# A decoder layer on one core: the remainder of x and the FFN's bias on GpSimd, and new orders on all engines

## The chip, the cores and the metric

One core of a Trainium2 chip runs the whole program. The metric is device time in microseconds (us); lower is better. The kernel before takes 1016.76 us, the median of three runs (1013.44 to 1016.9). One further execution was recorded by the hardware profiler, and all rows below are of that one.

## The reference

The input x has 128 sequences of 64 positions with 128 features in fp32; a context of the same shape goes into the second block. The layer is three residual blocks, each behind a layer norm without weights:

```python
x = x + self_attention(layernorm(x))           # 16 heads of 64, rotary embedding, causal mask, no biases
x = x + cross_attention(layernorm(x), ctx)     # 16 heads of 8, biases bq, bk, bv, bo
w = (weights >= 0) * 2 - 1                     # signs
x = x + clip(layernorm(x) @ w.T * scale + bias, -100, 100)
```

## The kernel before

A tile is 128 rows, that is two sequences, so there are NT = 64 tiles. The work on a tile is cut into stages 0 to 9. The kernel is a software pipeline: in step s an operation of stage k works on tile s + 1 - k, so about nine tiles are under way at once. Each of the five engines (PE for TensorE, DVE for VectorE, ACT for ScalarE, POOL for GpSimd, SP for SyncE) has a function `step` with its operations in an order written out by hand, and executes it strictly in order; between engines there are only semaphores (`wait_ge`, `then_inc`). The stage numbers are per engine, so an operation's place is given by its engine's order and its stage together. `run` (L208) writes steps 1 to 9 out, runs steps 10 to 61 in a loop of two steps a round, and writes steps 62 to 71 out. An operation marked `if not t.looped` waits in the written-out steps alone, since in the loop another wait implies it.

For one tile the work is, in the order of its data: statistics of x on VectorE (`bn_stats`, `bn_aggr`, `nmean`), the root on GpSimd (`root`, L753), `shift` and `xn` on ScalarE, the transpose of xn on PE, and copies of it by ScalarE: `xnT` (fp32) and `xnT_hi` (the part that the format fp32r holds). VectorE computes the remainder `xnT_lo` = xnT - xnT_hi from PSUM (L634). PE projects q and k with fp32 (`projection_t`, L334) and v with three fp32r products of the high and low parts (`projection`, L340 to L342). VectorE multiplies q and k by the rotary tables (L627); SyncE swaps the halves of the sine parts by four DMAs each (`swap`), and GpSimd adds (`qT`, `kT`, L789 and L797). Then follow the causal masks and scores on PE (L349, L359), maximum, subtraction and sum on VectorE, exp on ScalarE, `probs` on GpSimd, transposes of probs, attend (L368), the copy `oT` (L544), the out-projection (L375), x1, a second norm, the cross attention of the same form (L383 cross scores, L392 cross attend; L449 and L474 project the context), x2, a third norm, the FFN's one matmul (L431), its bias on VectorE from PSUM (`f_biased`, L682), clip and residual sum on GpSimd, and the store.

The cross-attention bias is added early on GpSimd: `x1_bo` = x1 + bo (L782), a tensor_tensor of 128x128 from SBUF.

PSUM is shared: three slots of two banks and two single banks, each with a list of its uses in cyclic order, for example

```python
        in_slot0 = [(6, a_cpT), (6, a_coT), (3, a_pT), (3, a_oT)]
        in_slot1 = [(2, a_v), (1, d_q), (2, d_sub)]
```

An entry is a stage and the semaphore that tells that this use has been read out. Before PE writes a use it waits (`read_out`, L234) until the use before it in the list, of whichever tile, has been read out.

SyncE's step is: load x_res, swap k, swap q, then the context's load, which waits for `t_cv` (the context's value projection on PE), the store of y, and the load of x two tiles ahead.

Of the kernel before, what the change touches and what calls it, by code (L numbers as in the profile page):

```python
# [32 lines left out]
def decoder_layer(nc, x, ctx_t, w_q, w_k, w_v_in, w_o, c_wq, c_wk, c_wv, c_wo, c_bq, c_bk, c_bv,  # L33
                  c_bo, f_w, f_scale, f_bias, ident_in, mask_in, rope_in, group_in, out):
    NT = x.shape[0] // P
    LAST_STAGE = 9
# [3 lines left out]
    with ExitStack() as ctx:  # L40
# [3 lines left out]
        def sem(name):  # L44
# [91 lines left out]
        x2nT = sb("x2nT", [P, P])  # L136
        f_biased = sb("f_biased", [P, D])
# [27 lines left out]
        a_cpT, a_coT, a_x2T, a_cq, a_ck, a_cv = map(sem, ["a_cpT", "a_coT", "a_x2T", "a_cq", "a_ck", "a_cv"])  # L165
# [4 lines left out]
        d_xlo, d_qsin, d_q, d_ksin, d_k, d_max, d_sub, d_sum, d_inv, d_x1 = map(  # L170
            sem, ["d_xlo", "d_qsin", "d_q", "d_ksin", "d_k", "d_max", "d_sub", "d_sum", "d_inv", "d_x1"])
        d_cmax, d_csub, d_csum, d_cinv, d_x2, d_ffn = map(
            sem, ["d_cmax", "d_csub", "d_csum", "d_cinv", "d_x2", "d_ffn"])
# [3 lines left out]
        g_q, g_k, g_x1bo, g_probs, g_cprobs, g_clipped, g_y = map(  # L177
            sem, ["g_q", "g_k", "g_x1bo", "g_probs", "g_cprobs", "g_clipped", "g_y"])
# [39 lines left out]
        C_PROBS_T, C_ATTEND, PROBS_T, ATTEND = range(4)  # L218
        in_slot0 = [(6, a_cpT), (6, a_coT), (3, a_pT), (3, a_oT)]
        c_probs_t_psum = c_attend_psum = probs_t_psum = attend_psum = slot[0]  # L220
        V, Q, SCORES = range(3)
        in_slot1 = [(2, a_v), (1, d_q), (2, d_sub)]
        v_psum = q_psum = scores_psum = slot[1]
        K, C_SCORES = range(2)
        in_slot2 = [(1, d_k), (4, d_csub)]
        k_psum = c_scores_psum = slot[2]
        X2_T, FFN, C_K, C_V, C_OUT = range(5)
        in_bank0 = [(8, a_x2T), (8, d_ffn), (4, a_ck), (5, a_cv), (6, d_x2)]
        x2_psum = ffn_psum = c_k_psum = c_v_psum = c_out_psum = bank[0]
        OUT, X1_T, C_Q, X_T = range(4)  # L230
        in_bank1 = [(4, d_x1), (4, a_x1T), (4, a_cq), (0, d_xlo)]
        out_psum = x1_psum = c_q_psum = x_psum = bank[1]
# [36 lines left out]
        def _(sp):  # L269
# [17 lines left out]
            def step(s):  # L287
                tx = Tile(s.base, s.off + 2)
                t2, t3, t4, t9 = (s.tile(stage) for stage in (2, 3, 4, 9))
                if t4.exists():  # L290
                    sp.dma_start(x_res[t4.par][:], x[bass.ds(t4.n * P, P), :]).then_inc(res_loaded[t4.par], 16)
                if t3.exists():
                    sp.wait_ge(d_ksin, t3.n + 1)
                    sp.sem_inc(s_to_k)
                    swap(k_swap, k_sin, k_swapped)
                if t2.exists():
                    sp.wait_ge(d_qsin, t2.n + 1)
                    if not t2.looped:
                        if t2.exists(1):
                            sp.wait_ge(g_q, t2.n)  # L300
                    sp.sem_inc(s_to_q)
                    swap(q_swap, q_sin, q_swapped)
                if t4.exists():
                    if t4.exists(2):
                        sp.wait_ge(t_cv, t4.n - 1)
                    sp.sem_inc(s_to_c)
                    sp.dma_start(ctxT[t4.par][:], ctx_t[:, bass.ds(t4.n * P, P)]).then_inc(ctx_loaded[t4.par], 16)
                if t9.exists():
                    sp.wait_ge(g_y, t9.n + 1)
                    sp.dma_start(out[bass.ds(t9.n * P, P), :], y[t9.par][:]).then_inc(y_stored[t9.par], 16)  # L310
# [16 lines left out]
        def _(pe):  # L327
# [74 lines left out]
            def step(s):  # L402
                t0, t1, t2, t3, t4, t5, t6, t8 = (s.tile(stage) for stage in (0, 1, 2, 3, 4, 5, 6, 8))
                if t2.exists():
                    pe.wait_ge(*read_out(in_slot1, V, s))
                    if not t2.exists(1):
                        pe.wait_ge(dve_setup, 1)
                    projection(v_psum, t2).then_inc(t_v, 1)
                if t8.exists():
                    if not t8.looped:  # L410
                        pe.wait_ge(*read_out(in_bank0, X2_T, s))
                    pe.wait_ge(a_xn[2], t8.n + 1)
                    transpose(x2_psum[:, 0:P], x2n[:], ident[:]).then_inc(t_x2T, 1)
                if t4.exists():
                    pe.wait_ge(*read_out(in_bank1, OUT, s))
                    if not t4.exists(1):
                        pe.wait_ge(rest_in, ALL_REST)
                    pe.wait_ge(a_oT, t4.n + 1)
                    out_proj(t4).then_inc(t_out, 1)
                if t6.exists():  # L420
                    if not t6.looped:
                        pe.wait_ge(*read_out(in_slot0, C_PROBS_T, s))
                    pe.wait_ge(g_cprobs, t6.n + 1)
                    transposes(c_probs_t_psum, cprobs[:].rearrange("p h k -> p (h k)")).then_inc(t_cpT, 1)
                if t8.exists():
                    if not t8.looped:
                        pe.wait_ge(*read_out(in_bank0, FFN, s))
                    if not t8.exists(1):
                        pe.wait_ge(dve_setup, 2)
                    pe.wait_ge(a_x2T, t8.n + 1)  # L430
                    mm(ffn_psum[:, 0:D], x2nT[:], fw[:], start=True, stop=True).then_inc(t_ffn, 1)  # L431
                if t1.exists():
                    pe.wait_ge(*read_out(in_slot1, Q, s))
                    if not t1.looped:
                        pe.wait_ge(a_xT, t1.n + 1)
                    if not t1.exists(1):
                        pe.wait_ge(w_in[0], 16)
                    projection_t(q_psum, w_qk[0], xnT[t1.par]).then_inc(t_q, 1)
                if t1.exists():
                    pe.wait_ge(*read_out(in_slot2, K, s))  # L440
                    if not t1.exists(1):
                        pe.wait_ge(w_in[1], 16)
                    projection_t(k_psum, w_qk[1], xnT[t1.par]).then_inc(t_k, 1)
                if t4.exists():
                    pe.wait_ge(*read_out(in_bank0, C_K, s))
                    if not t4.exists(1):
                        pe.wait_ge(rest_in, ALL_REST)
                    pe.wait_ge(ctx_loaded[t4.par], t4.landed)
                    mm(c_k_psum[:, 0:P], cwk[:], ctxT[t4.par][:], start=True, stop=True).then_inc(t_ck, 1)  # L449
                if t4.exists():  # L450
                    if not t4.looped:
                        pe.wait_ge(*read_out(in_bank1, X1_T, s))
                    pe.wait_ge(a_xn[1], t4.n + 1)
                    transpose(x1_psum[:, 0:P], x1n[:], ident[:]).then_inc(t_x1T, 1)
                if t6.exists():
                    if not t6.looped:
                        pe.wait_ge(*read_out(in_slot0, C_ATTEND, s))
                        pe.wait_ge(a_cpT, t6.n + 1)
                    pe.sem_inc(t_to_co)
                    cross_attend().then_inc(t_co, 1)  # L460
                if t2.exists():
                    pe.wait_ge(*read_out(in_slot1, SCORES, s))
                    if not t2.exists(1):
                        pe.wait_ge(act_setup, 2)
                    if not t2.looped:
                        pe.wait_ge(g_k, t2.n + 1)
# [3 lines left out]
                if t5.exists():  # L470
                    pe.wait_ge(*read_out(in_bank0, C_V, s))
                    if not t5.exists(1):
                        pe.wait_ge(rest_in, ALL_REST)
                    mm(c_v_psum[:, 0:D], ctxT[t5.par][:], cwv[:].rearrange("p a c -> p (a c)"),  # L474
                       start=True, stop=True).then_inc(t_cv, 1)
                if t4.exists():
                    if not t4.looped:
                        pe.wait_ge(*read_out(in_bank1, C_Q, s))
                    pe.wait_ge(a_x1T, t4.n + 1)
                    mm(c_q_psum[:, 0:P], cwq[:], x1nT[:], start=True, stop=True).then_inc(t_cq, 1)  # L480
                if t3.exists():
                    pe.wait_ge(*read_out(in_slot0, PROBS_T, s))
                    pe.wait_ge(g_probs, t3.n + 1)
                    transposes(probs_t_psum, probs[:].rearrange("p h k -> p (h k)")).then_inc(t_pT, 1)
                if t0.exists():
                    pe.wait_ge(*read_out(in_bank1, X_T, s))
                    pe.wait_ge(a_xn[0], t0.n + 1)
# [377 lines left out]
```

## Time and profile before

| | |
|---|---|
| median of 3 runs | 1016.76 us |
| profiled execution, own time | 1019.85 us |
| profiled execution, span (first to last instruction) | 1018.1 us |
| mean granted TensorE clock | 0.982 |
| PE busy | 959.4 us (94%) |
| VectorE busy | 885.8 us (87%) |
| GpSimd busy | 750.0 us (74%) |
| ScalarE busy | 690.3 us (68%) |

Busy time is the union of an engine's instructions. Matmuls overlap each other, so the mean length of one is more than the distance to the next; where one PE group starts behind another is the better measure of what it costs. The chain of waits follows the end of the run back: at each point it names the instruction that held up what came after. "issue" in it is time in which an engine waited for nothing that the profile shows.

### The profile page before, as it was taken

To read this page: it belongs to the slowest core of one execution; us is meant where nothing else is said; L and a number is where in the kernel's file an instruction comes from. 1 tells how busy PE (TensorE), PEld (TensorE's weight loads), DVE (VectorE), ACT (ScalarE), POOL (GpSimd) and SP (SyncE) were. 2 spreads that over 40 slices of the span, in tenths; PEclk is the share of its full clock that TensorE was granted. 3 is DMA by queue.
4 is the path that set the end of the run, shared out by engine and by line. 5 is a ranking of instruction groups with operands and counts; after the bars stand their busy time and mean duration, and the time that the engine had idled before them with its cause. 6 is when DMAs were issued, how large, how long until landed. Compare 5 with 4: busy or idle time off the path is not lost.

```text
span 1018.1 us, 45812 instructions
## 1 busy us (share of the span) xinstructions
PE 959.4 (94%) x18882; PEld 854.6 (84%) x18882; DVE 885.8 (87%) x1604; ACT 690.3 (68%) x1478; POOL 750.0 (74%) x839
## 2 busy tenths in 40 slices
PE   2689999999999999999999999999999999999885
PEld 2578888888898898889888988898898889888764
DVE  1779888899999999999999999999999999999753
ACT  1246667677777777777776777777777777776663
POOL 0466767777887878787778877887878787877744
PEclk9899999999999999999999999999999999999986
DMA  3434334334334433433343334333433433343200
GB/s 117 112 80 101 80 77 98 76 88 103 77 84 96 96 82 80 103 90 85 82 103 82 88 88 103 79 86 94 98 81 80 103 92 83 82 103 84 67 15 14
DMA packets 64396, 87.36 MB, mean 86 GB/s; under 512 B 13536, under 2 KB 47456, under 8 KB 64352
## 3 DMA queue, kind: packets, MB, share of 16 engines
q1 hardware_dynamic: 64352, 86.73, 35.7%
q8 instruction: 33, 0.54, 0.2%
q14 instruction: 11, 0.09, 0.0%
HBM read 15.37 MB, written 4.19 MB: 19 GB/s over the span
## 4 chain that ended last, share of the span: by engine, by line
PE 82%; POOL 4%; SPq 4%; DMA 4%; issue 2%; ACT 2%; DVE 1%; POOLq 0%; ACTq 0%; DVEq 0%
PE slot L334 19%; PE bank L375 10%; PE slot L399 10%; PE slot L368 6%; PE slot L383 6%; PE slot L359 6%; PE slot L392 5%; PE slot L340 4%; PE bank L474 3%; PE slot L341 3%; PE slot L342 3%; DMA k_swap<-k_sin 2%; POOL kT L797 2%; PE slot L349 2%; PE bank L493 1%
## 5 line engine op out<-in xcount | busy, mean ns | idle before, releaser
L334 PE MATMUL slot<-xnT,w_qk 128*128 128x128 f32 x2048 | 242.1, 277 | 9.1 <-ACT xnT_hi L541 6.9
L334 PEld LDWEIGHTS slot<-xnT,w_qk 128*128 128x128 f32 x2048 | 236.5, 194 | 10.5 <-issue 7.1
L797 POOL TENSOR_TENSOR kT<-k_cos,k_swap 128x1024 f32<-128x1024 f32 x64 | 151.4, 2366 | 114.2 <-DMA k_swap<-k_sin 114.2
L789 POOL TENSOR_TENSOR qT<-q_cos,q_swap 128x1024 f32<-128x1024 f32 x64 | 151.2, 2363 | 82.6 <-DMA q_swap<-q_sin 79.1
L375 PE MATMUL bank<-wo,oT 128*128 128x128 f32 x1024 | 124.9, 275 | 1.9 <-ACT oT L544 1.9
L375 PEld LDWEIGHTS bank<-wo,oT 128*128 128x128 f32 x1024 | 119.6, 192 | 8.0 <-issue 2.2
L792 POOL TENSOR_TENSOR cprobs<-cexps,cinv 128x1024 f32<-128x1024 f32 x64 | 122.0, 1906 | 0.5 <-DVE cinv L719 0.5
L768 POOL TENSOR_TENSOR probs<-exps,pinv 128x1024 f32<-128x1024 f32 x64 | 121.8, 1903 | 0.0
L756 POOL TENSOR_TENSOR rstd<-veps,neg_half 128x1 f32<-128x1 f32 x192 | 105.3, 548 | 15.1
L584 ACT ACTIVATE ck_j<-bank,cbk_j,jmask 128x128 f32<-128x128 f32 x256 | 96.1, 455 | 17.7 <-PE bank L449 17.0
L570 ACT ACTIVATE shift<-nmean,rstd 128x1 f32<-128x1 f32 x64 | 18.9, 295 | 123.4 <-POOL rstd L756 123.3
L544 ACT COPY oT<-slot 128x1024 f32<-128x1024 f32 x64 | 65.0, 1015 | 51.5 <-PE slot L368 51.5
L627 DVE TENSOR_TENSOR q_sin<-slot,rope_s 128x1024 f32<-128x1024 f32 x64 | 78.3, 1224 | 21.6 <-PE slot L334 21.6
L368 PEld LDWEIGHTS slot<-pT,v 64*64 64x64 f32 x4096 | 65.9, 134 | 25.8 <-issue 25.7
L722 DVE TENSOR_REDUCE pmax<-slot 128x16 f32<-128x1024 f32 x64 | 74.8, 1169 | 13.0 <-PE slot L359 13.0
L566 ACT COPY cpT<-slot 128x1024 f32<-128x1024 f32 x64 | 64.8, 1012 | 26.4 <-PE slot L399 26.1
L534 ACT COPY pT<-slot 128x1024 f32<-128x1024 f32 x64 | 64.8, 1012 | 23.3 <-PE slot L399 23.1
L643 DVE TENSOR_REDUCE psum_<-exps 128x16 f32<-128x1024 f32 x64 | 77.0, 1203 | 3.7 <-ACT exps L548 3.4
L736 DVE TENSOR_REDUCE cmax<-slot 128x16 f32<-128x1024 f32 x64 | 77.3, 1207 | 1.3 <-PE slot L383 1.3
L627 DVE TENSOR_TENSOR k_sin<-slot,rope_s 128x1024 f32<-128x1024 f32 x64 | 77.7, 1214 | 0.4 <-PE slot L334 0.4
L627 DVE TENSOR_TENSOR k_cos<-slot,rope_c 128x1024 f32<-128x1024 f32 x64 | 77.7, 1213 | 0.3 <-POOL kT L797 0.3
L688 DVE TENSOR_REDUCE csum<-cexps 128x16 f32<-128x1024 f32 x64 | 77.4, 1209 | 0.6 <-ACT cexps L563 0.6
(91 smaller groups left out, 2300.9 us busy)
## 6 DMA issues: line engine op xcount, KB each, us to landing
q_swap<-q_sin SPq DMA_DIRECT2D x256, 128.0 KB
k_swap<-k_sin SPq DMA_DIRECT2D x256, 128.0 KB, 2.3
x_in<-in_x SPq DMA_DIRECT2D x64, 64.0 KB, 1.8
x_res<-in_x SPq DMA_DIRECT2D x64, 64.0 KB, 1.8
ctxT<-in_ctx_t SPq DMA_DIRECT2D x64, 64.0 KB, 1.8
out_y<-y SPq DMA_DIRECT2D x64, 64.0 KB, 1.6
w_qk<-in_w_k SPq DMA_DIRECT2D x1, 512.0 KB, 3.5
w_qk<-in_w_q SPq DMA_DIRECT2D x1, 512.0 KB, 3.8
```

What stands on the lines that cost most here:

```text
L334: last = mm(cols, w[:, pair * P:(pair + 1) * P], xT[:], start=True, stop=True)
L368: last = mm(attend_psum[seq(par), col:col + SEQ], v[t.par][seq(b), head * HD:(head + 1) * HD], pT[seq(b), par * (PAIRS // 2) + pair // 2, ...
L375: last = mm(out_psum[:, 0:D], oT[t.par][:, pair, :], wo[:, pair, :], start=pair == 0, stop=pair == PAIRS - 1)
L399: last = transpose(to, squares_of, ident[:])
L584: last = nc.scalar.activation(ck_j[:, j, :], c_k_psum[:, 0:P], ACT.Identity, bias=cbk_j[:, j:j + 1], scale=jmask[:, j:j + 1])
L627: return tt(by_head(dst[:], SEQ), by_head(psum[:], SEQ), table[:].unsqueeze(1).broadcast_to([P, H, SEQ]), ALU.mult)
L688: reduce(csum[:], cexps[:], AX_X, ALU.add).then_inc(d_csum, 1)
L756: tt(rstd[k][:], veps[k][:], neg_half[:], ALU.pow).then_inc(g_rstd[k], 1)
L768: tt(probs[:], exps[:], for_heads(pinv, SEQ), ALU.mult).then_inc(g_probs, 1)
L789: tt(qT[:], q_cos[:], q_swap[:], ALU.add).then_inc(g_q, 1)
L792: tt(cprobs[:], cexps[:], for_heads(cinv, SEQ), ALU.mult).then_inc(g_cprobs, 1)
L797: tt(kT[:], k_cos[:], k_swap[:], ALU.add).then_inc(g_k, 1)
```

## The change

The remainder and the bias addition leave VectorE. ScalarE copies the FFN's output out of PSUM as it is (`f_raw`), and GpSimd adds the bias to it; GpSimd also subtracts xnT_hi from xnT, both in SBUF. The PSUM uses are dealt out anew: scores and cross attention's two uses have slot 0; v, q, transposed probs and attend have slot 1. The order of each engine's step is new, with other stage numbers; LAST_STAGE is 10, so steps 1 to 11 are written out ahead of the loop and steps 62 to 72 behind it. No other operation is added or removed. The core of the diff, cut:

```diff
-    LAST_STAGE = 9
+    LAST_STAGE = 10
...
-        in_slot0 = [(6, a_cpT), (6, a_coT), (3, a_pT), (3, a_oT)]
-        in_slot1 = [(2, a_v), (1, d_q), (2, d_sub)]
-        in_slot2 = [(1, d_k), (4, d_csub)]
-        in_bank0 = [(8, a_x2T), (8, d_ffn), (4, a_ck), (5, a_cv), (6, d_x2)]
-        in_bank1 = [(4, d_x1), (4, a_x1T), (4, a_cq), (0, d_xlo)]
+        in_slot0 = [(7, a_cpT), (7, a_coT), (3, d_sub)]
+        in_slot1 = [(3, a_v), (2, d_q), (4, a_pT), (4, a_oT)]
+        in_slot2 = [(2, d_k), (5, d_csub)]
+        in_bank0 = [(9, a_x2T), (5, d_x1), (9, a_f), (5, a_x1T), (5, a_cq)]
+        in_bank1 = [(2, a_xT), (5, a_ck), (6, a_cv), (7, d_x2)]
...
 VectorE
-                    tt(xnT_lo[t1.par][:], x_psum[:, 0:P], xnT_hi[t1.par][:].bitcast(F32), ALU.subtract).then_inc(d_xlo, 1)
-                    tt(f_biased[:], ffn_psum[:, 0:D], fbias[:], ALU.add).then_inc(d_ffn, 1)
 ScalarE, between shift[1] and x1n
+                if t8.exists():
+                    act.wait_ge(t_ffn, t8.n + 1)
+                    if not t8.looped:
+                        if t8.exists(1):
+                            act.wait_ge(g_fb, t8.n)
+                    copy(f_raw[:], ffn_psum[:, 0:D]).then_inc(a_f, 1)
 GpSimd
+                if t9.exists():
+                    pool.wait_ge(a_f, t9.n + 1)
+                    tt(f_biased[:], f_raw[:], fbias[:], ALU.add).then_inc(g_fb, 1)
+                if t2.exists():
+                    if not t2.looped:
+                        pool.wait_ge(a_xT, t2.n + 1)
+                    tt(xnT_lo[t2.par][:], xnT[t2.par][:], xnT_hi[t2.par][:].bitcast(F32), ALU.subtract).then_inc(g_xlo, 1)
```

The orders of a step, before and after (the number is the stage):

```
PE before: v2, x2 transpose 8, out-projection 4, transposes of cprobs 6, FFN 8, q1, k1, c_k 4, x1 transpose 4,
           cross attend 6, masks and scores 2, c_v 5, c_q 4, transposes of probs 3, x transpose 0, c_out 6,
           cross scores 4, attend 3
PE after:  x2 transpose 9, x transpose 2, v3, c_k 5, transposes of cprobs 7, out-projection 5, q2, k2, FFN 9,
           cross attend 7, c_v 6, x1 transpose 5, transposes of probs 4, c_q 5, c_out 7, masks and scores 3,
           attend 4, cross scores 5
SP before: x_res 4, swap k3, swap q2, context 4 (waits for t_cv), store 9, x
SP after:  context 5 (no wait in the loop), swap k3, swap q2, store 10, x_res 3, x
ScalarE after:  x1nT 5, shift0 1, cv_m 6, pT 4, cqT 5, shift2 8, xn 1, x2n 8, oT 4, x2nT 8, xnT and xnT_hi 1, exps 3,
           v 2, cpT 6, ck_j 4, cexps 5, shift1 4, f_raw 8, x1n 4, coT 6
GpSimd after:  qT 3, probs 4, root1 5, kT 3, root2 8, f_biased 9, xnT_lo 2, clip 9, y 9, cprobs 6, x1_bo 6, root0 0
VectorE after: k_sin 4, k_cos 4, cinv 8, pmax 5, x2 9, shifted 5, cmax 7, nmean0 2, sums 5, bn_stats0 1, pinv 5,
           cshifted 7, x1 6, stats and aggr of x1 6, stats of x2 9, aggr0 1, aggr2 9, nmean1 6, nmean2 9,
           q_sin 3, q_cos 3, csum 7
```

In the written-out steps nmean of tile 0 was in VectorE's step -1, ahead of its wait for the last weights (`rest_in`); with stage 2 it is in step 1, behind that wait and the three small operations that prepare the FFN's weights and bk.

## Rows read from the trace of the kernel before

**Rows 1.** Busy time by stretch: length, busy us (count) of each engine, clock, DMA share, GB/s.

```profile
0.00:50.00 50.00, 24.10 (x258) 20.93 (x258) 22.67 (x36) 10.44 (x23) 15.03 (x20) 0.93 0.45 116
50.00:200.00 150.00, 137.83 (x2615) 123.06 (x2615) 128.50 (x226) 95.88 (x200) 103.91 (x107) 0.99 0.36 84
200.00:940.00 740.00, 739.09 (x14926) 662.09 (x14924) 691.44 (x1258) 540.19 (x1165) 589.01 (x657) 1.00 0.38 89
946.00:1018.00 72.00, 52.37 (x990) 43.14 (x988) 37.78 (x75) 39.02 (x83) 37.17 (x54) 0.81 0.12 28
```

**Rows 2.** Chain of waits, fill: start us, length us, what.

```profile
19.38 3.77 PE slot L334 x16
...
91.46 0.30 PE bank L454
...
101.10 2.36 POOL kT L797
...
106.12 0.30 PE bank L454
...
187.35 1.41 issue
```

**Rows 3.** Chain of waits, the query projections of tiles 12 and 63.

```profile
197.50 3.57 PE slot L334 x32
...
946.05 1.80 PE slot L334 x16
```

**Rows 4.** Timeline of a step in the middle: start us, length us, engine, line, what.

```profile
500.02 1.16 PE L368 MATMUL slot<-pT,v 64*64 64x64 f32 x64
...
501.12 0.50 PE L340 MATMUL slot<-wv_hi,xnT_hi 128*128 128x512 f32 x1
...
501.25 1.01 ACT L544 COPY oT<-slot 128x1024 f32<-128x1024 f32 x1 [0.79 <-PE slot L368]
501.46 0.39 PE L341 MATMUL slot<-wv_lo,xnT_hi 128*128 128x512 f32 x1
...
501.69 0.40 PE L342 MATMUL slot<-wv_hi,xnT_lo 128*128 128x512 f32 x1
...
502.62 0.27 PE L413 MATMUL bank<-ident,x2n 128*128 128x128 f32 x1
...
502.73 1.95 PE L375 MATMUL bank<-wo,oT 128*128 128x128 f32 x16
...
510.82 1.10 PE L359 MATMUL slot<-kT,qT 64*64 64x64 f32 x64
...
511.85 0.49 PE L474 MATMUL bank<-cwv,ctxT 128*128 128x128 f32 x2
```

**Rows 5.** Waits from 100 to 940 us: us in total, times, longest us.

```profile
PE bank L454 <- ACT x1n L578: 4.2, 5, 1.2
```

**Rows 6.** Timeline of PE in the drain.

```profile
995.10 1.09 PE L383 MATMUL slot<-ck_j,cqT 32*64 32x256 f32 x16
996.13 0.33 PE L413 MATMUL bank<-ident,x2n 128*128 128x128 f32 x1
996.29 0.93 PE L399 MATMUL slot<-ident,cprobs 128*128 128x128 f32 x7
```

**Rows 7.** Groups by line: what, count, busy us, mean ns of one, idle before.

```profile
L634 DVE TENSOR_TENSOR xnT_lo<-bank,xnT_hi 128x128 fp32r<-128x128 f32 x64 | 17.9, 280 | 7.2 <-ACT xnT_hi L541 7.2
...
L782 POOL TENSOR_TENSOR x_bo<-x,cbo 128x128 f32<-128x128 f32 x64 | 29.1, 455 | 0.0
...
L359 PE MATMUL slot<-kT,qT 64*64 64x64 f32 x4096 | 72.6, 222 | 0.0
```

**Rows 8.** Chain of waits, drain: start us, length us, what.

```profile
966.92 1.71 PE slot L359 x48
...
973.47 1.02 ACT oT L544
...
974.63 2.02 PE bank L375 x16
```

More of the change, by code:

```diff
@@ L136, in decoder_layer @@
         x2nT = sb("x2nT", [P, P])
+        f_raw = sb("f_raw", [P, D])
         f_biased = sb("f_biased", [P, D])
@@ L414, in step @@
[L414 to L428, printed above, removed]
+                t2, t3, t4, t5, t6, t7, t9 = (s.tile(stage) for stage in (2, 3, 4, 5, 6, 7, 9))
+                if t9.exists():
+                    if not t9.looped:
+                        pe.wait_ge(*read_out(in_bank0, X2_T, s))
+                    pe.wait_ge(a_xn[2], t9.n + 1)
+                    transpose(x2_psum[:, 0:P], x2n[:], ident[:]).then_inc(t_x2T, 1)
@@ L444, in step @@
[L444 to L454, printed above, removed]
@@ new lines, in step @@
+                if t5.exists():
+                    if not t5.looped:
+                        pe.wait_ge(*read_out(in_bank0, X1_T, s))
+                    pe.wait_ge(a_xn[1], t5.n + 1)
+                    transpose(x1_psum[:, 0:P], x1n[:], ident[:]).then_inc(t_x1T, 1)
+                if t4.exists():
+                    pe.wait_ge(*read_out(in_slot1, PROBS_T, s))
+                    if not t4.looped:
+                        pe.wait_ge(g_probs, t4.n + 1)
+                    transposes(probs_t_psum, probs[:].rearrange("p h k -> p (h k)")).then_inc(t_pT, 1)
@@ L522, in step @@
             def step(s):
-                t1, t2, t3, t4, t5, t6, t7, t9 = (s.tile(stage) for stage in (1, 2, 3, 4, 5, 6, 7, 9))
-                if t6.exists():
-                    act.wait_ge(t_cq, t6.n + 1)
-                    nc.scalar.activation(cqT[:], c_q_psum[:, 0:P], ACT.Identity, bias=cbq[:]).then_inc(a_cq, 1)
-                if t9.exists():
-                    if not t9.looped:
-                        act.wait_ge(d_nm[2], t9.n + 1)
-                    act.wait_ge(g_rstd[2], t9.n + 1)
-                    nc.scalar.activation(shift[2][:], nmean[2][:], ACT.Identity, scale=rstd[2][:]).then_inc(a_nb[2], 1)
@@ L567, in step @@
-                if t5.exists():
-                    act.wait_ge(d_nm[1], t5.n + 1)
-                    act.wait_ge(g_rstd[1], t5.n + 1)
-                    nc.scalar.activation(shift[1][:], nmean[1][:], ACT.Identity, scale=rstd[1][:]).then_inc(a_nb[1], 1)
+                t1, t2, t3, t4, t5, t6, t8 = (s.tile(stage) for stage in (1, 2, 3, 4, 5, 6, 8))
+                if t5.exists():
+                    act.wait_ge(t_x1T, t5.n + 1)
+                    copy(x1nT[:], x1_psum[:, 0:P]).then_inc(a_x1T, 1)
@@ new lines, in step @@
+                if t4.exists():
+                    act.wait_ge(t_pT, t4.n + 1)
+                    copy(wide(pT), probs_t_psum[:]).then_inc(a_pT, 1)
+                if t5.exists():
+                    act.wait_ge(t_cq, t5.n + 1)
+                    nc.scalar.activation(cqT[:], c_q_psum[:, 0:P], ACT.Identity, bias=cbq[:]).then_inc(a_cq, 1)
+                if t8.exists():
+                    if not t8.looped:
+                        act.wait_ge(d_nm[2], t8.n + 1)
+                    act.wait_ge(g_rstd[2], t8.n + 1)
+                    nc.scalar.activation(shift[2][:], nmean[2][:], ACT.Identity, scale=rstd[2][:]).then_inc(a_nb[2], 1)
@@ L630, in step @@
             def step(s):
-                t0, t1, t2, t3, t4, t5, t6, t7, t8 = (s.tile(stage) for stage in (0, 1, 2, 3, 4, 5, 6, 7, 8))
+                t1, t2, t3, t4, t5, t6, t7, t8, t9 = (s.tile(stage) for stage in (1, 2, 3, 4, 5, 6, 7, 8, 9))
+                if t4.exists():
+                    dve.wait_ge(t_k, t4.n + 1)
+                    if t4.exists(1):
+                        dve.wait_ge(k_swapped, SWAPS * t4.n)
+                    if not t4.exists(1):
+                        dve.wait_ge(rope_ready, 1)
+                    times(k_sin, k_psum, rope_s).then_inc(d_ksin, 1)
@@ new lines, in step @@
+                if t9.exists():
+                    if not t9.looped:
+                        dve.wait_ge(t_cout, t9.n + 1)
+                    if t9.exists(2):
+                        dve.wait_ge(g_y, t9.n - 1)
+                    tt(x2[t9.par][:], c_out_psum[:, 0:D], x1_bo[t9.par][:], ALU.add).then_inc(d_x2, 1)
+                if t5.exists():
+                    dve.wait_ge(d_max, t5.n + 1)
+                    tt(shifted[:], by_head(scores_psum[:], SEQ), for_heads(pmax, SEQ), ALU.subtract).then_inc(d_sub, 1)
@@ L657, in step @@
[L657 to L659 removed]
+                if t9.exists():
+                    dve.wait_ge(d_stats[2], t9.n + 1)
                     dve.sem_inc(d_to_mv)
                     nc.vector.bn_aggr(mv[2][:], stats[2][:]).then_inc(d_mv[2], 1)
[L662 to L664 removed]
```

535 lines of the change are left out of this document (270 added, 265 removed).

## The prediction

> **What bounds the kernel now.** I read the busy time by stretches first [rows 1]. TensorE (PE) is the wall: between 200 and 940 us it is busy for 739.1 of 740 us, with the full clock granted. VectorE has 691.4 of 740 there, GpSimd 589.0 and ScalarE 540.2, so none of them can be the bound unless an order makes it wait. PE's idle time lies at the ends: 25.9 us of the first 50, 12.2 us between 50 and 200, 19.6 us of the last 72, and 0.9 us in all that lies between.
>
> Then the chain of waits. In the middle it is PE's own instructions alone. The query projection of tile 12 starts it at 197.50 and that of tile 63 at 946.05 [rows 3]; 748.55 us over 51 tiles is 14.68 us per tile. In the fill the chain leaves PE. From the transpose of x1n at 91.46 it goes on through scores, c_v, SyncE's queue and the swap of k to GpSimd's kT at 101.10, and by the roots and ScalarE back to the next such transpose at 106.12 [rows 2]. One round is 14.66 us: this loop is as long as PE's own work, so in the fill, where a step has less PE work, and where a swap lands late, the loop sets the pace, and in the middle it still costs 4.2 us of waits [rows 5].
>
> **The change, part by part.** *The moved operations.* VectorE loses the remainder, 280 ns [rows 7], and a bias addition of the same size: 0.56 us per tile of the 691.4/740 x 14.68 = 13.7 us that it is busy. GpSimd gains two additions of 128x128 out of SBUF; its nearest one of that size, x_bo, takes 455 ns [rows 7], so 0.91 us on 589.0/740 x 14.68 = 11.7 us, 12.6 in all. ScalarE gains one copy out of PSUM; I estimate 0.3 us on 10.7, since it copies eight times as many columns (oT) in 1.01 [rows 4]. All three stay under PE's period. PE waits for none of the removed instructions in the middle, so their removal is worth 0 by itself, and so is their addition as long as the cover is there: the remainder is wanted by the V projection a step later, the bias chain only by the store. If that cover were gone, GpSimd's 0.91 us would be the price per tile.
>
> *PE's order in the middle.* PE executes the same instructions; what changes is who follows whom. (a) The V projection follows the small attention matmuls now: its first matmul takes 0.34 us (501.12 to 501.46) and the next 0.23 [rows 4]. After the change it follows a transpose: -0.11 us. (b) Scores are followed by a full-size matmul now. The group starts at 510.82 and lasts 1.10; less one matmul of 0.222 [rows 7] its last one starts at 511.70, and c_v starts at 511.85 [rows 4]: a gap of 0.15, against about 0.015 inside the group (0.88/63). After the change attend follows, in the same 64x64 form. No row shows that pair: between 0.15 and 0.015 I take the latter, as the gap inside a group of that form is the nearest row: -0.13 (bounds 0 and -0.13). (c) The transpose of x2n will follow the cross scores, as happens once in the drain: 996.13 to 996.29, 0.16 [rows 6], where it takes 0.11 now (502.62 to 502.73) [rows 4]: +0.05. (d) x1n is no longer behind the k swap: SyncE gets to the swap of k without a wait for c_v in front, and kT is due only 14.7 us + 6 after the projection, so that loop has several us of room. The 4.2 us of waits over 57 tiles [rows 5] go: -0.07. What is late next there is the bias copy f_raw, which stands between shift and x1n on ScalarE: FFN to the transpose is covered by cross attention and c_v, 64 small matmuls like attend's in 1.10 us [rows 4], against my estimate of 0.9 us for copy (0.3), x1n (0.5) and handoffs.
> (e) One wait is added. V now shares its PSUM slot with attend, so it waits for ScalarE's copy oT. That copy starts 1.23 us after attend (501.25 against 500.02) and takes 1.01 [rows 4]; PE needs another 0.14 to see it (the copy at 973.47 + 1.02, out-projection at 974.63) [rows 8]: 2.38 us. The cover is attend itself, 1.10, the cross scores, 1.03 (995.10 to 996.13) [rows 6], and two transposes, 0.27: 2.40 us, less up to 0.02 by how the groups join. That is a tie; I put +0.06 for it (bounds 0 and +0.15). Behind V stands all of PE.
> Sum per tile: -0.11 - 0.13 + 0.05 - 0.07 + 0.06 = -0.20 us; over 51 tiles -10 us (bounds -0.26 and +0.02: -13 and +1).
>
> *The fill.* The first projection starts at 19.38 [rows 2]. VectorE's nmean of tile 0 now stands behind the wait for the last weights and their preparation, and nmean, shift, xn, transpose and copies follow it: an estimate of eight short steps of about 0.3 us, +2.5 us. Against that V of tile 1 no longer waits until the scores of tile 0 are read out, since they sit in another slot; two VectorE passes of about 1.2 us (the estimate used below) go, -2.4. The 12.2 us of idle time between 50 and 200 [rows 1] belong mostly to the k loop. After the change the longest loop that I find is scores, pmax, shifted, exps, sums, probs, root, kT, scores: an estimate of 1.3 (masks and the group of 1.10 [rows 4]) + 4 x 1.2 (passes over 1,024 columns, where oT takes 1.01 [rows 4]) + 2 for probs + 3.2 for root and kT (part of the 5.0 us between kT and the transpose [rows 2]) + 0.7 of handoffs = 12 us, under PE's work of a full step. I take 9 of the 12.2 us as gone; 3 remain for stalls that no wait explains, such as 1.41 us of "issue" at 187.35 on PE [rows 2], since two more steps of the fill and one more of the drain are written out. Sum: -9 (bounds 0 and -12).
> The Trainium skill (Runtime: NRT & Kernel Launch, Instruction fetch mechanics) says that code is fetched ahead strictly in sequence, and that this is hidden. By that rule the 3 us would go too and the sum would be 3 us lower; the stall of 1.41 us in straight code does not agree with it.
>
> *The drain.* From the last query projection to the end are 72 us, with 19.6 idle [rows 1, 3]. The scores of tile 63 start about 966.9, 20.9 us after the projection [rows 8], because their k waits in SyncE's queue. In the new order it is swapped some 5 us earlier, and the step is shorter by the absent projections: -3. From those scores to the cross scores of tile 63 (995.10 [rows 6]) pass 28 us, where the dependent chain alone (ten passes of about 1.2, the small steps of a norm, four PE groups of 1 to 2) makes an estimate of some 20: the rest is other tiles' work in front, in order. In the new order SyncE, ScalarE and PE have fewer of them in front of tile 63's: I take 5 of the 8, about a quarter of the 19.6 us that idle there: -5. The tail has f_raw and an addition on GpSimd in place of one on VectorE: 0.3 + 0.46 - 0.29, +0.5, and handoffs, +0.5. Sum -7 (bounds +2 and -11).
>
> **The sum.** -10 - 9 - 7 = -26 us. The profiled execution has a span of 1018.1 and an own time of 1019.85 us: 993.9. The median of the runs shown is 1016.76, 3.1 lower; on that footing 991 us.
>
> **The rivals.**
> A, *the period stays.* Another wait takes the place of (d), or the gaps between groups do not shrink. For it: 0.26 us is little, and the tie at (e) is exact. Against it: the gaps are read from rows. Only the ends gain: 1017 - 16 = 1001.
> B, *the ends stay.* Stalls of new code or waits in steps that lack some stages eat the gain of fill and drain. For it: each engine has its own order, and three more steps are written out. Against it: the loop of 14.66 us is opened. 1017 - 10 = 1007.
> C, *nothing.* PE has 0.9 us idle in 740, so relieving VectorE buys nothing, and the ends lose in one place what they gain in another: 1017.
> D, *slower: V behind oT.* ScalarE works in order, and oT stands behind pT, cqT, shift, xn and x2n. The point from which this decides: a stall of 26/51 = 0.5 us per tile eats the whole gain. If one large ScalarE instruction of 1.0 us comes in front of oT, because pT or a root is late, PE loses up to 1.0 x 51 = 51 us: 1017 - 26 + 51 = 1042. For it: no slack in (e), and attend is one of the last groups of PE's step. Against it: by the rows ScalarE idles about 0.4 us before oT in my layout of the step (0.79 now [rows 4]).
>
> **How the numbers follow.** Forecast 0.58, A 0.15, B 0.10, C 0.08, D 0.09. A change under 0.5%, 5 us, could hardly be told from none. Forecast, A and B are faster by more than that, 0.83; C is the same, 0.08; D slower, 0.09. The range takes in A and B with their own spread and the lower bounds: the forecast's bounds add up to -36 (981), a little more for code that is fetched freely; the upper end reaches past B and stops short of C. 977 to 1011 leaves out C, D and a rest, about 0.2.
>
> **What would show it.** Right: a distance of 14.4 to 14.55 us between the query projections in the middle; attend 0.01 to 0.02 us behind the last scores matmul; no wait of PE for x1n; PE's idle time between 50 and 200 us under 5; kT done well before its scores. Wrong: PE waiting for oT in front of V by more than 0.2 us per tile (D), a distance of 14.65 or more (A), more than 12 us idle in the fill or 70 us after the last projection (B).

## The result and the profile after

The changed kernel takes 987.2 us (median of 4 runs, 986.94 to 987.84) against 1016.8 (4 runs, 1013.44 to 1019.28): a ratio of 0.971, 95% interval 0.968 to 0.974. The prediction said 991, range 977 to 1011. The profiled execution of after has a span of 986.0 us; that of before has 1018.1.

Busy time of the kernel after by stretch, columns as in [rows 1], which it answers:

```profile
0.00:50.00 50.00, 24.25 (x221) 21.74 (x225) 21.37 (x34) 10.29 (x23) 16.43 (x23) 0.93 0.42 113
50.00:200.00 150.00, 145.19 (x2916) 129.08 (x2906) 135.84 (x221) 108.08 (x228) 119.82 (x133) 1.00 0.40 94
200.00:910.00 710.00, 709.68 (x14579) 647.65 (x14577) 675.80 (x1140) 548.43 (x1187) 621.00 (x742) 1.00 0.39 91
914.00:986.00 72.00, 53.80 (x1039) 44.24 (x1031) 42.41 (x80) 45.18 (x98) 45.59 (x66) 0.88 0.15 36
```

PE is still the wall in the middle: 709.68 of 710 us. Between 50 and 200 us it idles 4.8 us, where it idled 12.2. VectorE is at 95.2% of the middle (93.4% before), so it was not relieved in share: it does less for a tile, and a tile passes faster.

The chain of waits of the kernel after, at the query projections of tiles 12 and 63 and at two stalls behind them [rows 3]:

```profile
186.80 3.57 PE slot L342 x32
...
195.44 1.38 issue
...
919.50 3.57 PE slot L342 x32
...
928.00 1.10 issue
```

Tile 12 starts its projection 10.7 us earlier than before (197.50). From there to tile 63 it takes 732.70 us, 14.37 per tile, where it took 14.68: 15.9 us less over 51 tiles. From the projection of tile 63 to the end it takes 66.5 us, where it took 72.05: 5.5 less. These three are the 32.1 us by which the spans differ.

The timeline of a step in the middle of after; it answers [rows 4], with the cross scores, the transposes and the V projection now behind the attention:

```profile
510.45 1.10 PE L367 MATMUL slot<-kT,qT 64*64 64x64 f32 x64
511.38 1.10 PE L376 MATMUL slot<-pT,v 64*64 64x64 f32 x64
512.41 1.09 PE L391 MATMUL slot<-ck_j,cqT 32*64 32x256 f32 x16
512.56 1.01 ACT L570 COPY oT<-slot 128x1024 f32<-128x1024 f32 x1 [0.46 <-PE slot L376]
513.43 0.33 PE L416 MATMUL bank<-ident,x2n 128*128 128x128 f32 x1
513.60 0.27 PE L421 MATMUL bank<-ident,xn 128*128 128x128 f32 x1
513.62 0.50 PE L348 MATMUL slot<-wv_hi,xnT_hi 128*128 128x512 f32 x1
513.96 0.40 PE L349 MATMUL slot<-wv_lo,xnT_hi 128*128 128x512 f32 x1
```

Matmuls overlap, so read from one start to the next. The scores' group takes 0.93 us (510.45 to 511.38), where it took 1.03. V starts at 513.62, 0.05 us behind the end of oT (512.56 + 1.01), and so it does in every tile between 200 and 900 us (0.052 to 0.056): the wait of step (e) is real, and in each of these tiles it is the last thing that V waits for. V's first matmul still takes 0.34 (513.62 to 513.96), though a transpose stands in front of it.

The moved operations, by line [rows 7]: GpSimd takes 457 ns for each, ScalarE 266 ns for the copy that feeds the bias addition.

```profile
L811 POOL TENSOR_TENSOR xnT_lo<-xnT,xnT_hi 128x128 fp32r<-128x128 f32 x64 | 29.3, 457 | 0.2 <-ACT xnT_hi L578 0.2
L807 POOL TENSOR_TENSOR f_biased<-f_raw,fbias 128x128 f32<-128x128 f32 x64 | 29.2, 457 | 3.6 <-ACT f_raw L609 3.5
...
L609 ACT COPY f_raw<-bank 128x128 f32<-128x128 f32 x64 | 17.0, 266 | 82.2 <-PE bank L465 82.2
```

For all comparisons below, two tables are worked out from the timelines of PE. The first gives for each profiled execution the start of the query projections of tiles 12 and 63, the distance per tile between them, and the rest of the span behind the latter (us; the timeline has these starts 0.16 to 0.20 us ahead of the chain).

| kernel | tile 12 | tile 63 | per tile | rest | median | ratio to before |
|---|---|---|---|---|---|---|
| before | 197.3 | 945.9 | 14.678 | 72.2 | 1016.8 | 1 |
| after | 186.6 | 919.3 | 14.367 | 66.6 | 987.2 | 0.971 (0.968 to 0.974) |
| e1, move alone | 197.0 | 947.5 | 14.715 | 70.7 | 1019.3 | 1.003 (1.001 to 1.006) |
| e2, move undone | 194.3 | 1000.9 | 15.816 | 69.2 | 1068.0 | 1.050 (1.046 to 1.053) |
| e7, undone from PSUM | 186.8 | 920.8 | 14.393 | 65.3 | 989.1 | 0.973 (0.970 to 0.976) |
| e3, scores apart | 186.8 | 936.0 | 14.690 | 66.4 | 1005.1 | 0.989 (0.985 to 0.992) |
| e4, root ahead in before | 203.4 | 1014.5 | 15.904 | 68.6 | 1082.1 | 1.064 (1.060 to 1.067) |
| e8, root behind in after | 192.7 | 930.0 | 14.457 | 70.4 | 1002.2 | 0.985 (0.982 to 0.988) |
| e5, attention last | 195.0 | 989.8 | 15.584 | 66.8 | 1058.2 | 1.040 (1.038 to 1.043) |
| e6, x behind V | 196.2 | 977.6 | 15.322 | 66.2 | 1045.8 | 1.027 (1.024 to 1.030) |
| i1, early start | 182.6 | 915.0 | 14.361 | 67.2 | 983.3 | 0.967 (0.964 to 0.969) |
| i2, and V first | 182.3 | 914.0 | 14.347 | 67.3 | 982.8 | 0.965 (0.962 to 0.968) |

The second gives the mean distance from the start of a PE group to the start of the next one (ns, 200 to 900 us, 47 to 49 tiles). Groups that differ by less than 5 ns in all three (Q and K, out-projection, both large transposes, masks, c_v, cross scores) are left out.

| group | before | after | after minus before | e3, scores apart |
|---|---|---|---|---|
| c_k | 275 | 222 | -53 | 222 |
| x1 transpose | 231 | 109 | -122 | 109 |
| FFN | 223 | 317 | +94 | 317 |
| cross attention | 800 | 788 | -12 | 788 |
| scores | 1031 | 931 | -100 | 1031 |
| attention | 1145 | 1039 | -106 | 1092 |
| x2 transpose | 108 | 164 | +56 | 164 |
| x transpose | 129 | 28 | -101 | 28 |
| V | 1503 | 1506 | +3 | 1492 |
| c_q | 223 | 223 | 0 | 317 |
| cross output projection | 317 | 317 | 0 | 418 |

The changes from before to after sum to -341 ns. Per tile between tiles 12 and 63 it is -311; of the 30 between them, 27 are the stall of 1.38 us at 195.44, spread over 51 tiles, which lies outside of the table's stretch.

### The profile page after: what moved, and what is told of

The parts are those of the page before. It is cut to its first block, busy times and chain, and to the rows that moved or that the text cites. A ratio compares the mean times of both kernels' runs of the same rounds, so it can differ in the third digit from the quotient of the medians.

```text
span 986.0 us, 45696 instructions
## 1 busy us (share of the span) xinstructions
PE 936.9 (95%) x18882; PEld 846.4 (86%) x18882; DVE 879.4 (89%) x1476; ACT 715.2 (73%) x1542; POOL 805.6 (82%) x967
## 4 chain that ended last, share of the span: by engine, by line
PE 90%; DMA 2%; SPq 2%; POOL 2%; issue 2%; ACT 1%; DVE 1%; POOLq 0%; ACTq 0%; DVEq 0%
PE slot L342 23%; PE bank L383 11%; PE slot L407 11%; PE slot L391 6%; PE slot L376 6%; PE slot L367 6%; PE slot L400 5%; PE slot L348 3%; PE slot L349 3%; PE slot L350 3%; PE bank L476 3%; PE slot L357 2%; PE bank L416 2%; PE bank L434 2%; PE bank L465 1%
## 5 line engine op out<-in xcount | busy, mean ns | idle before, releaser
L769 POOL TENSOR_TENSOR veps<-mv,eps 128x1 f32<-128x1 f32 x192 | 36.6, 191 | 58.5 <-DVE mv L707 29.1
L663 DVE TENSOR_REDUCE pmax<-slot 128x16 f32<-128x1024 f32 x64 | 78.1, 1220 | 4.6 <-PE slot L367 4.2
L672 DVE TENSOR_TENSOR shifted<-slot,pmax 128x1024 f32<-128x1024 f32 x64 | 77.7, 1214 | 0.1
L640 DVE TENSOR_TENSOR q_cos<-slot,rope_c 128x1024 f32<-128x1024 f32 x64 | 77.7, 1214 | 0.0
```

The costliest lines, as they stand in the source:

```text
L640: return tt(by_head(dst[:], SEQ), by_head(psum[:], SEQ), table[:].unsqueeze(1).broadcast_to([P, H, SEQ]), ALU.mult)
L663: reduce(pmax[:], by_head(scores_psum[:], SEQ), AX_X, ALU.max).then_inc(d_max, 1)
```

## The experiments

The theory: the orders gain, through PE's neighbours, the place of the root in the k loop and the ends, and the move of the two operations gains nothing by itself. The main rival: VectorE, busy for over 93% of the middle, was the bound in effect, and its relief gains.

**e1, the move alone.** The kernel before, its orders kept:

```diff
-  VectorE: xnT_lo = x_psum - xnT_hi;   f_biased = ffn_psum + fbias
+  GpSimd, ahead of kT:       xnT_lo = xnT - xnT_hi
+  ScalarE, behind cpT:       f_raw = copy(ffn_psum)
+  GpSimd, ahead of the clip: f_biased = f_raw + fbias
```

> The kernel before with its own orders; only the two operations change their engines: the remainder of x is formed by GpSimd from SBUF (between cprobs and kT), the FFN's sum is copied out of PSUM by ScalarE behind cpT, and its bias is added by GpSimd. Theory (the gain comes from the orders, not from the relief of VectorE): TensorE keeps its period of about 14.68 us per tile, so 1017 us, between 0 and +6 us, since GpSimd's roots come 0.7 us later in the step. Rival (the relief of VectorE, busy for 93% and more of the middle, is what gains): at least 0.2 us per tile, 12 us or more below the kernel before, 1005 us or less.

Measured: a ratio of 1.003, 3 us slower. The theory holds and the rival falls. The busy time of e1 between 200 and 900 us, columns as in [rows 1] (VectorE's is the third):

```profile
200.00:900.00 700.00, 696.63 (x14106) 624.11 (x14106) 639.68 (x1092) 518.51 (x1147) 599.28 (x714) 1.00 0.38 89
```

VectorE is down to 639.68 of 700 us, 91.4%, and PE's period is no shorter (14.715 us per tile against 14.678): VectorE was not the bound.

**e2, the move undone in the new orders.** The kernel after, with

```diff
-  GpSimd: xnT_lo = xnT - xnT_hi;  f_biased = f_raw + fbias;  ScalarE: f_raw = copy(ffn_psum)
+  VectorE, ahead of psum_:          xnT_lo = xnT - xnT_hi      (both in SBUF)
+  VectorE, between q_cos and csum:  f_biased = ffn_psum + fbias
```

> The kernel after with its own orders; only the two operations go back to VectorE: the remainder of x ahead of the sum of the exps (from the SBUF copy), the FFN's bias addition from PSUM between q_cos and the cross sum; the copy of the FFN's sum on ScalarE is gone. Theory (orders): about the time of the kernel after, 987 us, between 0 and +5 us, VectorE then busy for some 98% of the middle. Rival (relief of VectorE): +12 us or more over the kernel after, 999 us or more.

Measured: 1068.0 us, some 80 over the kernel after. By the numbers alone the rival wins, by far more than it asked for. The groups by line and the timeline of e2 say otherwise:

```profile
L676 DVE TENSOR_TENSOR xnT_lo<-xnT,xnT_hi 128x128 fp32r<-128x128 f32 x44 | 93.9, 2134 | 0.0
```

```profile
523.60 2.36 POOL L781 TENSOR_TENSOR qT<-q_cos,q_swap 128x1024 f32<-128x1024 f32 x1
...
523.97 2.15 DVE L676 TENSOR_TENSOR xnT_lo<-xnT,xnT_hi 128x128 fp32r<-128x128 f32 x1
526.04 1.21 DVE L679 TENSOR_REDUCE psum_<-exps 128x16 f32<-128x1024 f32 x1
```

The remainder, read from two SBUF tiles, takes 2134 ns in place of 280 [rows 7]. It begins 0.37 us after GpSimd's qT and ends 0.16 after it (523.60 + 2.36 = 525.96). VectorE is busy for 688.17 of 700 us in this kernel and becomes the bound. It takes both, two SBUF operands and qT beside them. In the fill of e2 the same instruction is as short as before where no qT runs:

```profile
67.81 0.28 DVE L676 TENSOR_TENSOR xnT_lo<-xnT,xnT_hi 128x128 fp32r<-128x128 f32 x1
```

And in e7 below, where one operand comes from PSUM, it takes 0.29 us even where qT runs from before its start until behind its end (at 80.55). The Trainium skill (SBUF — State Buffer, Who interferes with whom) says that a VectorE instruction with two SBUF inputs contends with a GpSimd instruction that reads SBUF; these rows agree, 2134 ns beside qT and 0.28 us without it.

**e7, undone in the old form.** As e2, but the remainder from PSUM, in time for c_k, which needs the bank:

```diff
-  VectorE, ahead of psum_:               xnT_lo = xnT - xnT_hi
+  VectorE, between shifted and cmax:     xnT_lo = x_psum - xnT_hi
-  in_bank1 = [(2, a_xT), ...
+  in_bank1 = [(2, g_xlo), ...
```

> As the kernel with the move undone, but in the form of the kernel before: the remainder of x is formed by VectorE from PSUM, between shifted and cmax, and bank 1 is free only then; the bias addition from PSUM stands between q_cos and the cross sum. Theory: what cost 80 us there was the remainder read from two SBUF tiles, which took 2.13 us in place of 0.28, as it did not end before GpSimd's qT; from PSUM it takes 0.28 us again and the time falls back to 987 to 1005 us, with VectorE close to 99% busy (it has some 0.39 us per tile of true idle time in the kernel after, and the two operations take about 0.40). Rival (VectorE has no room for them in any form): 1030 us or more.

Measured: 989.1 us; its ratio to before, 0.973 (0.970 to 0.976), and that of after, 0.971 (0.968 to 0.974), cannot be told apart. The remainder and the busy time of e7:

```profile
L667 DVE TENSOR_TENSOR xnT_lo<-bank,xnT_hi 128x128 fp32r<-128x128 f32 x64 | 18.6, 291 | 15.8 <-ACT xnT_hi L576 15.6
```

```profile
200.00:900.00 700.00, 699.87 (x14380) 637.48 (x14378) 676.32 (x1222) 533.00 (x1122) 572.13 (x634) 1.00 0.39 91
```

At 291 ns from PSUM the operation fits VectorE, which is at 96.6% (I had expected close to 99%), and PE stays at 699.87 of 700. With e1 this settles the first question from both sides: the move gains nothing in the old orders (3 us are lost) and nothing measurable in the new ones. The change's gain is its orders'.

**e3, scores apart.** The kernel after, with one group moved:

```diff
   masks(); scores()
+  cross output projection
   attend()
```

> The kernel after with one TensorE group moved: the cross output projection stands between the scores and the attention on V. Theory: two more changes between groups of small matmuls and whole ones, each of which costs some 0.1 us, so the scores' group goes back to about 1.03 us and the attention's to about 1.09 us: +0.15 to +0.25 us per tile, +10 to +16 us over the kernel after, 997 to 1003 us. Rival (the gain of the two groups is from the k loop or from VectorE): 0, 987 us.

Measured: 1005.1 us, some 18 over the kernel after and just above the range. Between the profiled executions (1002.4 and 986.0 us) the whole of it lies in the middle: 14.690 us per tile against 14.367, 16.5 us over 51 tiles, with fill and rest unchanged (first table). PE in the chain of e3:

```profile
502.70 0.93 PE slot L367 x64
503.63 0.42 PE bank L506 x2
504.05 1.09 PE slot L376 x64
```

The cross output projection takes 0.42 between two small groups and 0.32 elsewhere. The second table has the rest: scores +100 ns, attention +53, c_q in front of the masks +94, cross output projection +101. I had counted the first two and not what the full-size neighbours pay. The kernel before goes through six such changes of form in a step, the kernel after through five, e3 through seven. The Trainium skill (TensorEngine Tiling (Array Packing), Key Properties) says that a change of the tiling mode drains TensorE; the table agrees that each costs, between 53 and 101 ns at a place.

**e4, the root ahead of kT, in the kernel before.**

```diff
+  root(t4, 1)                 # x1
   kT = k_cos + k_swap
   root(t0, 0)
-  root(t4, 1)
```

> The kernel before with one pair of GpSimd operations moved: the root of the second layer norm (x1) goes ahead of kT, which waits for SyncE's swap of k. Theory: x1n no longer hangs on the swap of k; its waits on TensorE go (0.07 to 0.12 us per tile, 4 to 6 us over 51 tiles) and the chain through the fill shortens by some 6 us: 8 to 12 us below the kernel before, 1005 to 1009 us. Rival (the waits went with SyncE's queue order or with VectorE's order, and this place of the root alone does nothing): 1017 us.

Measured: 1082.1 us, 67 slower. Both theory and rival miss. The chain of e4 goes through GpSimd in every step:

```profile
505.76 0.20 DVE mv L666
...
506.29 0.55 POOL rstd L754
506.84 2.34 POOL kT L801
...
509.40 0.56 POOL rstd L754
...
510.33 0.39 ACT x1n L576
510.77 0.33 PE bank L454
```

Now kT stands behind x1's variance (506.84 instead of whenever the swap is there), and x1n behind kT after all, since ScalarE forms the shift of the first norm ahead of x1n and that norm's root was left behind kT. The loop takes 15.9 us, longer than PE's work. The place of one instruction in an order cannot be judged without the orders of the engines that feed it; e8 asks the same question where those are right.

**e8, the root behind kT, in the kernel after.**

```diff
-  root(t5, 1)                 # x1
   kT = k_cos + k_swap
+  root(t5, 1)
```

> The kernel after with GpSimd's root for the second layer norm (x1) put behind kT, as it stands in the kernel before. Theory (the place of the root opens the k loop): the waits of TensorE for x1n come back, 0.05 to 0.12 us per tile, and the fill loses 2 to 6 us: 5 to 13 us over the kernel after, 992 to 1000 us. Rival (the x1 transpose now stands behind the cross attention and c_v, over 1 us later than x1n's old need, and that alone covers it): 987 us.

Measured: 1002.2 us, some 15 over the kernel after and above the range. Between the profiled executions it is 14.4: 6.1 in the fill, 4.6 in the middle (14.457 against 14.367 per tile), 3.7 in the drain, which I had not counted. In the middle x1n ends 0.05 us ahead of its transpose again, in 47 of 48 tiles; c_v takes 360 ns (325 in after) and the x1 transpose 164 (109), and these 90 ns are the whole loss per tile. The chain of e8 in the fill is again the loop of [rows 2], from a late swap through kT, root and x1n to PE:

```profile
54.90 4.09 DMA k_swap<-k_sin
...
59.12 2.37 POOL kT L792
...
61.72 0.56 POOL rstd L771
...
62.69 0.50 ACT x1n L612
...
63.32 0.45 PE bank L482
```

So what opened that loop is GpSimd's order, with the root ahead of kT; SyncE's order alone (unchanged in e8) does not.

**e5, the cover of oT taken away.** The kernel after, with the cross scores ahead of the attention:

```diff
   masks(); scores()
+  cross_scores()
   attend()
-  cross_scores()
```

> The kernel after with the cross scores put ahead of the attention on V, so that only the two small transposes stand between the attention and the next V projection, which waits for the copy of the attention (oT) out of the same PSUM slot. Theory: in the kernel after, the cross scores (1.02 us) are the cover of that copy (1.01 us); without them TensorE stands for 0.85 to 1.1 us in every tile: 1040 to 1055 us, and the wait shows in front of V, on oT. Rival (the prediction's case D was priced at about 0.5 us per tile): about 1018 us. Second rival (the copy is not what V waits for): 987 us.

Measured: 1058.2 us, some 70 more and just above the range: 1.22 us per tile in the middle, 62 us, and 8 in the fill. PE's waits of e5 name oT (us in total, times, longest):

```profile
PEld slot L348 <- ACT oT L570: 41.5, 45, 1.0
...
PE slot L348 <- ACT oT L570: 31.9, 45, 0.8
```

The distance from the x transpose to V grows from 28 to 985 ns: 0.96 us per tile is the wait without its cover. The other 0.3 us is forms again: scores ahead of the cross scores take 1114 ns (931 in after), the attention 1160 (1039). So the wait has the size of the theory, and the prediction's point of decision for case D, 0.5 us per tile, is a plausible loss: one displaced group would have cost twice that.

**e6, the x transpose behind V.** In the kernel after:

```diff
-  x transpose
   V projection
+  x transpose
   c_k
```

> The kernel after with the x transpose put behind the V projection instead of ahead of it. Theory (the 0.10 us per tile that the x transpose gained came from its neighbour: it follows another transpose and V follows it): the x transpose costs some 0.11 us again in place of 0.03, V and its first gap stay as they are: +0.05 to +0.12 us per tile, 990 to 995 us. Rival (as the prediction had it, V gains from no longer following small matmuls, and the x transpose is the same anywhere): 987 us.

Measured: 1045.8 us, a miss. The waits of PE show why: c_k shares bank 1 with the x transpose and waits for ScalarE's two copies out of it.

```profile
PE bank L433 <- ACT xnT_hi L577: 26.1, 46, 0.6
```

The experiment does not price the neighbour. It still shows one thing: without the x transpose in front, the distance from the x2 transpose to V is 224 ns, against 164 + 28 = 192 for both transposes in after, and V takes 1497 against 1506. So the x transpose costs nothing where it stands in the kernel after: V waits for oT in that time anyway.

**i1 and i2, a faster start.** What the first tile needs was held behind the wait for the late loads. i1:

```diff
   VectorE:
-  step(Step(0));  wait(rest_in);  prepare fw, cbk_j;  run from step 1
+  steps 0 to 3;   wait(rest_in);  prepare fw, cbk_j;  run from step 4
   ScalarE, GpSimd:
-  step(Step(0));  wait(rest_in);  run from step 1
+  steps 0 to 2;   wait(rest_in);  run from step 3
```

> The kernel after, with ScalarE, VectorE and GpSimd running the first steps of the fill ahead of their wait for the late loads, which only later steps need (the mean of the first tile stood behind that wait and the preparation of the FFN's weights). Theory: the first Q starts at about 16 us in place of 21.3, and the whole fill keeps most of that: 3 to 5.5 us below the kernel after, 982 to 984 us. Rival (the fill is bound by the swaps' transfers or by the loads, which do not move): 0 to 1 us.

Measured: 983.3 us (6 runs, 981.09 to 984.4). The timeline of i1: the mean of the first tile at 12.68 (19.11 in after) and the first projection at 15.70 (21.27).

```profile
12.68 0.15 DVE L682 TENSOR_REDUCE nmean<-mv 128x1 f32<-128x1 f32 x1
...
15.70 1.62 PE L342 MATMUL slot<-xnT,w_qk 128*128 128x128 f32 x6 [0.57 <-ACT xnT_hi L578]
```

Of these 5.6 us, 4.0 are left at tile 12 (182.6 against 186.6). i2 adds the copy of V ahead of the exps on ScalarE for the first three tiles:

> The kernel with the early start, and in addition ScalarE's copy of V stands ahead of the exps for the first three tiles, where Q waits for it (5.2 us of TensorE's waits in two places). Theory: Q no longer waits there and the fill keeps part of it: 1 to 4 us below the kernel with the early start, 979 to 982 us. Rival (the exps that are now later set the next step of the fill, so nothing is kept): 983 us.

Measured: 982.8 us (5 runs, 981.15 to 983.14), not to be told from i1. Tile 2 starts its projection 3.2 us earlier (35.0 against 38.2); by tile 4 (64.0, 65.3) 1.3 of it are left and by tile 6 (93.3, 93.2) nothing. The rival holds: the loop behind takes it back. i1 is the simpler of the two, and all of its runs lie below all of the kernel after's.

## Why the prediction was right or wrong, by its steps

**Moved operations, 0.** Right to within 3 us, by e1 and e7. The prediction weighed them by PE's waits alone. It did not ask what the remainder would cost on VectorE out of SBUF, and had no need to.

**(a), V no longer behind small matmuls, -0.11.** The mechanism is wrong: V's first matmul takes 0.34 us behind a transpose too, and V's distance changed by +3 ns. What fell by a like amount is the x transpose, 129 to 28 ns; by e6 it fills time in which V waits for oT. That the size came out is luck.

**(b), attention right behind scores, -0.13.** Right in kind. The scores' last gap went from 0.148 to 0.049 us, not to 0.015: -0.10. The attention lost 0.106 as well, which the prediction had not counted: 0.053 because it no longer enters from another form (e3, where the scores are not in front of it, has 1092 ns), and 0.053 behind it, where the cross scores follow and no longer V (its last gap fell from 0.202 to 0.148). That is -0.206 in sum. e3 shows what the joint is worth: separating the groups gives back 0.32 us per tile.

**(c), the x2 transpose, +0.05.** Measured +0.056.

**(d), x1n no longer waits, -0.07.** The size is near, but the row was read wrongly. [rows 5] covers 100 to 940 us, and the prediction spread its 4.2 us over the tiles of the middle. All five waits lie between 100 and 200 us; between 200 and 900 the kernel before has none that the view names. What was there is finer. Two steps of before by the timeline, x1n on ScalarE, c_k and the transpose of x1n on PE:

```profile
508.98 0.48 ACT L578 ACTIVATE x1n<-x,shift,rstd 128x128 f32<-128x128 f32 x1
509.19 0.39 PE L449 MATMUL bank<-ctxT,cwk 128*128 128x128 f32 x2
509.51 0.33 PE L454 MATMUL bank<-ident,x1n 128*128 128x128 f32 x1
...
523.47 0.48 ACT L578 ACTIVATE x1n<-x,shift,rstd 128x128 f32<-128x128 f32 x1
...
524.02 0.39 PE L449 MATMUL bank<-ctxT,cwk 128*128 128x128 f32 x2
524.24 0.27 PE L454 MATMUL bank<-ident,x1n 128*128 128x128 f32 x1
```

In the one the transpose starts 0.05 us behind x1n, in the next 0.29. In the former, 0.32 us pass from c_k to the transpose, in the latter 0.22. After the change x1n ends 0.34 us ahead of its transpose (508.34 and 508.68). c_k, the x1 transpose, FFN and the cross attention together lost 93 ns; that this is x1n's lateness is argued from these rows, and e8 bears it out, where x1n is late again and costs 90 ns. That the prediction's -0.07 came near it is luck. And the cause was put on SyncE's queue; e8 shows GpSimd's order instead.

**(e), V waits for oT, +0.06.** V waits in every tile, but at next to no cost: PE starts it 0.05 us after the copy. The 0.14 were taken from the drain, where PE had stood still [rows 8]. What the wait takes, the x transpose fills: V starts 28 ns behind the start of that transpose, so the wait can hold it up by no more than that.

**The middle.** -0.20 predicted, -0.31 measured, outside the bound of -0.26. The mis-sized terms: (b) by -0.08, (e) by -0.06, (d) by -0.02, together with 0.01 on each of (a) and (c) -0.14; the stall at 195.44 takes 0.03 of it back. (a) kept its size under another name. Two of the signs that the prediction named were missed: 14.37 us lies under its 14.4 to 14.55, and the attention starts 0.049 us behind the last scores matmul, not 0.01 to 0.02.

**The fill, -9.** Measured -10.7 at tile 12. The late start was +1.9 us (21.27 against 19.38) where +2.5 was estimated; from there to the projection of tile 2 the timeline has 21.7 us, where it had 23.6: -2.0, where -2.4 was predicted for the separate slots. PE's idle time between 50 and 200 us fell to 4.8, "under 5". The opened loop is 6.1 of the gain by e8, and the shorter period in tiles 4 to 12 some 8 x 0.31 = 2.5; about 2 us more stay unassigned. Two stalls without a named wait, 1.38 and 1.10 us, are there as feared, but only the second lies in code that is written out (step 64). The first is in step 13, the loop's first round, and so was the 1.41 us at 187.35 that the prediction read as straight code (step 11). No run here shows what these stalls wait for.

**The drain, -7.** Measured -5.5. The timeline of after has the scores and the cross scores of the last tile here:

```profile
939.98 1.10 PE L367 MATMUL slot<-kT,qT 64*64 64x64 f32 x64
...
962.67 1.99 PE L391 MATMUL slot<-ck_j,cqT 32*64 32x256 f32 x16 [0.18 <-ACT cqT L556]
```

The scores come 20.65 us after the projection, which starts at 919.33 by the timeline, where it was 20.8: the -3 for the earlier swap did not come. In the chain kT of that tile starts at 937.06, behind the sum x1 (935.25) and its statistics: it waits for the root in front of it, as the new order has it. From those scores to the cross scores it is 22.7 us, where it was 28.4: -5.7, predicted -5. The tail is 23.3 against 23.0: +0.3, predicted +1.

The -5.7 are not all the order's. The stretch from the scores to the cross scores of the last tile in before, in after and in e1, which has PE's order of before (columns as in [rows 1]):

```profile
966.70:995.10 28.40, 23.22 (x450) 19.69 (x442) 14.86 (x30) 17.77 (x39) 13.21 (x20) 0.87 0.06 16
939.98:962.67 22.69, 17.91 (x436) 14.83 (x429) 14.46 (x29) 17.38 (x39) 13.69 (x24) 0.99 0.04 11
968.21:993.87 25.66, 20.45 (x450) 17.07 (x442) 14.30 (x28) 17.85 (x41) 13.87 (x24) 0.98 0.06 17
```

The granted clock was 0.87 in before: TensorE ran a part of the stretch at 1.2 GHz and not at 2.4, the scores themselves among it (1.92 us, 1.10 in after). PE had been busy for 17.23 us of the 20.81 ahead of it (18.28 of 20.65 in after). In e1 the clock was 0.98 and the stretch 25.7 us long. By this pair about 3 of the 5.7 us go with the clock and 3 with the order, and the match with the predicted 5 is in part luck. In e8 the drain is 3.7 us longer, 3.1 of it ahead of the scores, and there too the clock is lower (0.93, 1.00 in after); how much of it is the root's place is not shown.

**The rivals.** A and B would have had one part without the other; both came. C fell: PE had 0.9 us idle, but the gaps between its groups are counted as busy, and there the time was. D did not happen: ScalarE's 0.46 us in front of oT is the slack that the layout gave it (0.4).

## What to carry to other kernels

Where an engine is busy for 99.9% of the time, look at the distances between the starts of its groups before calling it exhausted: who stands next to whom was worth some 0.25 us in 14.7 here, and nothing in the busy time shows it. Before spreading a total of waits over a loop, see where they lie. Before crediting an order with a shorter drain, compare the granted clocks. An operation moved between engines can be free in one form and ruinous in another (291 ns from PSUM, 2134 from SBUF beside GpSimd's qT), so test the move and the order separately.

## What the runs showed of the hardware

The V projection's first matmul takes 0.34 us behind a transpose and behind the attention alike, its others 0.23. Full-size matmuls pay for a small neighbour on either side: c_q goes from 223 to 317 ns ahead of the masks, and the cross output projection from 317 to 418 when the scores stand in front of it too. And a VectorE subtraction of 128x128 that reads two SBUF tiles waited out GpSimd's qT, 2134 ns on the mean of 44, where it takes 0.28 us without qT beside it.
